# RWKV layer: an earlier gram for the inverse, v turned in 64x64 tiles, a bank for each head's right-hand side

## What was changed

It reorders the layer and deals PSUM banks anew. R is projected ahead of the gate's and value's low-rank products, and V behind the turned gram. VectorE makes the near masks ahead of the keys' other operand (k_ready). v is turned by 64x64 products, copied by VectorE instead of ScalarE; NV gets its own bank and its own scaling for each head. The sums at the ends come from one pair of products over a joint tile of rk and v, and y's first token is written directly, without a copy. ScalarE copies r ahead of tanh_v and the table load. GpSimd scales the bonus' head matrix after the centring, for the next layer.

```diff
-            ORDER = ["x_w", "x_a", "x_w x_a", "x_k", "x_k x_r", "x_r", "x_v", "x_v x_g", "x_g"]
+            ORDER = ["x_w", "x_a", "x_w x_a", "x_k", "x_k x_r", "x_v", "x_v x_g", "x_r", "x_g"]
...
-            K_BANKS, W2_BANKS, A2_BANK, V2_BANK, V_BANK, R_BANK = (1, 2), (3, 4), 5, 6, 3, 4
-            KK_SUMS = psum[:, 5, 400:404]
+            K_BANKS, W2_BANKS, A2_BANK, V2_BANK, V_BANK, R_BANK = (5, 6), (3, 4), 1, 2, 3, 4
+            KK_SUMS = psum[:, 4, 400:404]
             CHAIN, Z_BANKS, GRAM = (7, 0, 1), (2, 3, 4), (5, 6)
-            V_TURNED, NV, ENDS = psum[:, 2, 0:192], psum[:, 2, 192:384], psum[:, 2, 400:416]
+            V_TURNED = (psum[:, 2, 0:64], psum[:, 4, 0:64], psum[:, 2, 64:128])
+            ENDS = psum[:, 6, 400:416]
...
+            def nv_place(n):
+                return psum[:, Z_BANKS[n], 192:256]
...
 # GpSimd
-                        if layer:
-                            gps.wait_ge(*at("bonus_sums", 0))
-                        for m in range(2):
-                            gps.tensor_scalar(heads_rk[:, m], const("heads")[:, m], ve(layer, "r_k")[:, m:m + 1], None, ALU.mult).then_inc(sm["heads_scaled"], 1)
...
                             centre_weights(gps, (layer + 1) % 2, *at("centring", 0))
+                            gps.wait_ge(*at("early_in", 16))
+                            gps.wait_ge(*at("bonus_sums", 1))
+                            scale_heads(layer + 1)
...
 # TensorE: R, then g1, then v2; the sums; the turned gram; V
                         pe.wait_ge(*at("k_squared", 2))
-                        pe.wait_ge(*at("a2_tanh", 2))
+                        pe.wait_ge(*at("r_copied", 1))
...
+                        pe.wait_ge(*at("a2_tanh", 2))
                         pe.wait_ge(*at("b_ready", 2))
-                        pe.wait_ge(*at("kf_ready", 1))
-                        pe.wait_ge(*at("v1_copied", 1))
-                        pe.wait_ge(*at("g1_tanh", 1))
...
                         last.then_inc(sm["turned_made"], 1)
 
+                        for m in range(2):
+                            last = project_half(both(V_BANK)[:, m], we(layer, "W_v"), m, "x_v", "x_v x_g")
+                        last.then_inc(sm["v_made"], 1)
...
                         pe.wait_ge(*at("v_new", 1))
-                        pe.wait_ge(*at("rk_ready", 1))
-                        for j in range(NB):
-                            pe.matmul(V_TURNED[half(1 - j), 0:128], v[:, 0, T * j:T * j + 64], const("centre"), start=True, stop=True)
-                            pe.matmul(V_TURNED[half(1 - j), 128:192], v[:, 1, T * j:T * j + 64], const("centre_low"), start=True, stop=True)
-                        for m in range(2):
-                            pe.matmul(ENDS[:, 4 * m:4 * m + 4].rearrange("p (b t) -> p b t", b=NB), const("heads")[:, m], at_ends(rk[:, m]), start=True, stop=True)
-                            last = pe.matmul(ENDS[:, 8 + 4 * m:12 + 4 * m].rearrange("p (b t) -> p b t", b=NB), const("centre"), at_ends(v[:, m]), start=True, stop=True)
+                        pe.wait_ge(*at("kk_floor", 1))
+                        for h in SYSTEMS:
+                            for j in range(NB):
+                                last = pe.matmul(V_TURNED[h][half(1 - j)], v[rows(h), h // 2, T * j:T * j + 64], const("centre")[rows(h), rows(h)], start=True, stop=True)
                         last.then_inc(sm["v_turned"], 1)
...
                         pe.wait_ge(*at("v_turned_copied", 1))
-                        pe.wait_ge(*at("ends_copied", 1))
                         for n in SYSTEMS:
                             pe.wait_ge(*at("gram_ready", n + 1))
-                            last = square(pe, NV[:, 64 * n:64 * n + 64], lambda j: gram[half(1 - j), n, j, 0], lambda j: v_tokens[half(1 - j), n])
-                        last.then_inc(sm["nv_made"], 1)
+                            square(pe, nv_place(n), lambda j: gram[half(1 - j), n, j, 0], lambda j: v_tokens[half(1 - j), n]).then_inc(sm["nv_made"], 1)
+                        pe.wait_ge(*at("rk_ready", 1))
+                        for j in range(NB):
+                            last = pe.matmul(ENDS[half(j)], const("heads")[half(j), 0, half(j)], rkv[half(j)].rearrange("p (n t) -> p n t", t=T)[:, :, 0:T:T - 1],
+                                             start=True, stop=True)
+                        last.then_inc(sm["ends_made"], 1)
...
 # VectorE
-                        dve.wait_ge(*at("nv_made", 1))
-                        dve.tensor_tensor(turned[:, :, 2], NV.rearrange("p (n t) -> p n t", n=3), spread(rho[:, 1, 0:3], 2, 64), ALU.mult).then_inc(sm["nv_copied"], 1)
...
+                        dve.wait_ge(*at("v_turned", 1))
+                        dve.tensor_copy(v_tokens[:, 0:3:2], psum[:, 2, 0:128].rearrange("p (h c) -> p h c", h=2))
+                        dve.tensor_copy(v_tokens[:, 1], V_TURNED[1]).then_inc(sm["v_turned_copied"], 1)
+                        for n in SYSTEMS:
+                            dve.wait_ge(*at("nv_made", n + 1))
+                            dve.tensor_scalar(turned[:, n, 2], nv_place(n), rho[:, 1, n:n + 1], None, ALU.mult).then_inc(sm["nv_copied"], 1)
...
-                        dve.wait_ge(*at("y_own", 1))
-                        dve.tensor_copy(by_images(y)[:, :, :, 0], by_images(y_own)[:, :, :, 0]).then_inc(sm["y_first"], 1)
+                        dve.wait_ge(*at("y_own", 2))
...
 # ScalarE
+                        act.wait_ge(*at("r_made", 1))
+                        act.activation(r[:, :], both(R_BANK), ACT.Copy).then_inc(sm["r_copied"], 1)
                         act.wait_ge(*at("v2_made", 1))
```

More of the change, by code:

```diff
@@ L941, in build @@
             mixed.update({n: sbuf(rwkv, "mixed_" + n.replace(" ", "_"), C) for n in PAIRS})
-            ORDER = ["x_w", "x_a", "x_w x_a", "x_k", "x_k x_r", "x_r", "x_v", "x_v x_g", "x_g"]
-            r, v, kf, thw, tha, thv, kk, kb, gain = [sbuf(rwkv, n, 2, C) for n in
-                ("r", "v", "k_final", "tanh_w", "tanh_a", "tanh_v", "kk", "kk_a", "k_gain")]
+            ORDER = ["x_w", "x_a", "x_w x_a", "x_k", "x_k x_r", "x_v", "x_v x_g", "x_r", "x_g"]
+            r, kf, thw, tha, thv, kk, kb, gain = [sbuf(rwkv, n, 2, C) for n in
+                ("r", "k_final", "tanh_w", "tanh_a", "tanh_v", "kk", "kk_a", "k_gain")]
             logw, grow, shrink, vd = [sbuf(rwkv, n, 2, C) for n in ("log_decay", "grow", "shrink", "v_difference")]
-            rk, bonus, xg_c, y_own = [sbuf(rwkv, n, 2, C) for n in ("rk", "bonus", "y_gain_gate", "y_own")]
+            rkv = sbuf(rwkv, "rk_and_v", 4 * C)
+            rk, v = [rkv[:, k:k + 2 * C].rearrange("p (m c) -> p m c", m=2) for k in (0, 2 * C)]
+            bonus, xg_c, y_own = [sbuf(rwkv, n, 2, C) for n in ("bonus", "y_gain_gate", "y_own")]
             low_wa, low_v, low_g = [sbuf(rwkv, n, C) for n in ("low_w_a", "low_v", "low_g")]
@@ L961, in build @@
             heads_rk = sbuf(rwkv, "heads_r_k", 2, 128)
-            ends = sbuf(rwkv, "rk_and_v_at_ends", 2, 8)
+            ends = sbuf(rwkv, "v_at_ends", 4, 2)
             derived = sbuf(rwkv, "derived", 5, 2)
@@ L1041, in build @@
             N1_VAR, MEANS_BANK = 7, 6
-            LOW_WA, LOW_V, LOW_G = psum[:, 0, 0:C], psum[:, 0, 256:256 + C], psum[:, 7, 0:C]
-            K_BANKS, W2_BANKS, A2_BANK, V2_BANK, V_BANK, R_BANK = (1, 2), (3, 4), 5, 6, 3, 4
-            KK_SUMS = psum[:, 5, 400:404]
+            LOW_WA, LOW_V, LOW_G = psum[:, 0, 0:C], psum[:, 0, 256:256 + C], psum[:, 2, 264:264 + C]
+            K_BANKS, W2_BANKS, A2_BANK, V2_BANK, V_BANK, R_BANK = (5, 6), (3, 4), 1, 2, 3, 4
+            KK_SUMS = psum[:, 4, 400:404]
             CHAIN, Z_BANKS, GRAM = (7, 0, 1), (2, 3, 4), (5, 6)
-            V_TURNED, NV, ENDS = psum[:, 2, 0:192], psum[:, 2, 192:384], psum[:, 2, 400:416]
+            V_TURNED = (psum[:, 2, 0:64], psum[:, 4, 0:64], psum[:, 2, 64:128])
+            ENDS = psum[:, 6, 400:416]
             Y = (5, 6), (0, 1)
-            G2_BANK, BONUS_BANKS, GN_VAR, O_BANKS = 2, (3, 4), (5, 6), (3, 4)
+            G2_BANK, BONUS_BANKS, GN_VAR, O_BANKS = 4, (2, 3), (5, 6), (2, 3)
             N2_VAR, HID, OUT = 7, (0, 1, 5, 6, 2, 7), (3, 4)
@@ L1060, in half @@
                 return slice(64 * j, 64 * j + 64)
-            def at_ends(ap):
-                return ap.rearrange("p (b t) -> p b t", b=NB)[:, :, 0:T:T - 1]
+            def nv_place(n):
+                return psum[:, Z_BANKS[n], 192:256]
             PER_LAYER = {}
@@ L1068, in build @@
                     (1, "means_made means_copied n1_var n1_log n1_rstd lead1 lead2 tokens0 tokens1 wa1_made w1_tanh a1_copied a2_made v1_made v1_copied "
-                     "v2_made g1_made g1_tanh g1_ready v_made r_made r_copied kk_sums kk_floor rho_ready kb_ready kf_ready v_new v_kept "
-                     "k_ready gram_made v_turned v_turned_copied nv_made nv_copied rk_ready ends_made ends_copied y_own y_first "
```

(78 more changed lines are left out.)

## The program it belongs to

```python
for i in range(6):
    # time_mix on layer_norm(x)
    r, k, v = xr @ W_r, xk @ W_k, xv @ W_v
    v = v + (v_first - v) * sigmoid(v0 + xv @ v1 @ v2)      # layers 1 to 5
    kk = k * k_k;  kk = kk / max(norm(kk), 1e-12)
    k = k * (1 + (a - 1) * k_a)
    def step(S, (r, w, k, v, a, b)):                        # a = -kk, b = kk * a
        S = S * w + (S @ a) outer b + v outer k
        return S, S @ r                                     # y
    y = group_norm_heads(y) + sum(r * k * r_k) * v
    x = x + (y * g) @ W_o
    x = x + relu(mix(layer_norm(x)) @ W_ck) ** 2 @ W_cv
```

## Baseline

| | before |
|---|---|
| time, median of 3 (lowest to highest) | 383.32 us (380.38 to 383.72) |
| the profiled execution's own time | 378.51 us |
| span of the slowest core (core 7); of core 0 | 376.7 us; 365.6 us |
| busy on core 7: PE, DVE, ACT, POOL | 88%, 47%, 45%, 30% |
| mean granted TensorE clock, core 7 | 0.966 |
| L1495, copy y<-y_own, core 7: shortest, longest of 6 | 159 ns, 3590 ns |
| L1495 on core 0: shortest, longest of 6 | 159 ns, 180 ns |

### Profiler output for the unedited kernel

One profiled execution on the slowest core, in us unless ns is written; L12 is line 12 of the kernel. 1 busy time (PEld: TensorE's weight loads), 2 busy tenths in 40 slices (PEclk: granted clock), 3 DMA queues, 4 the chain that ended last, 5 costly groups with the idle time before them and its releaser, 6 DMA issues. The chain is left out here.

```text
span 376.7 us, 9784 instructions; the slowest of 8 cores (365.6 to 376.7 us)
## 1 busy us (share of the span) xinstructions
PE 331.7 (88%) x3961; PEld 272.7 (72%) x3961; DVE 178.6 (47%) x590; ACT 169.1 (45%) x488; POOL 113.4 (30%) x188
## 2 busy tenths in 40 slices
PE   6999688878988989989999699899996998998985
PEld 4676566566765877778778677887786678966985
DVE  3061122371016574665475745764566448542931
ACT  1434431442555543654375244743562447444830
POOL 0000000986002391157027500680076005000820
PEclk9899999986999999999999799999998999999999
DMA  8999999400004800640092005500730000000000
GB/s 178 320 314 329 331 304 302 166 2 0 2 1 129 260 3 2 209 179 2 3 321 68 2 2 206 183 3 2 278 110 3 0 3 3 3 0 2 0 2 14
DMA packets 5771, 39.92 MB, mean 106 GB/s; under 512 B 736, under 2 KB 1376, under 8 KB 3680
## 3 DMA queue, kind: packets, MB, share of 16 engines
q1 hardware_dynamic: 5728, 39.31, 32.0%
HBM read 39.18 MB, written 0.13 MB: 104 GB/s over the span
## 5 line engine op out<-in xcount | busy, mean ns | idle before, releaser
L91 PE MATMUL psum<-zeros 128*128 128x512 bf16 x199 | 55.2, 400 | 4.6 <-PEq L1631 1.7
L91 PEld LDWEIGHTS psum<-zeros 128*128 128x128 bf16 x199 | 19.1, 102 | 20.2 <-issue 7.8
L1156 POOL TENSOR_TENSOR squared<-kk 128x130 f32<-128x130 f32 x12 | 5.8, 484 | 61.4 <-ACT kk L1565 61.4
L677 POOL MEMSET ffn_hn_features<- 128x130 f32 x1 | 0.2, 207 | 63.9 <-POOLq L621 63.9
L1102 ACT ACTIVATE squared<-x 128x130 f32<-128x130 f32 x22 | 5.8, 309 | 24.9 <-DVE x L1545 13.1
L205 POOL TENSOR_TENSOR row_sums<-row_sums 128x384 f32<-128x384 f32 (+4 forms) x30 | 15.0, 500 | 2.4
L1542 DVE TENSOR_TENSOR mix_hidden<-mix_rectified 128x130 f32<-128x130 f32 x36 | 9.3, 295 | 11.0 <-ACT mix_rectified L1630 11.0
L1630 ACT ACTIVATE mix_rectified<-psum 128x130 f32<-128x130 f32 x36 | 9.1, 281 | 12.1 <-PE psum L1390 12.1
L1111 PE MATMUL psum<-z,far_T 64*64 64x64 f32 x144 | 7.2, 236 | 6.3 <-DVE z L1500 5.9
L1617 ACT ACTIVATE squared<-y 128x130 f32<-128x130 f32 x12 | 3.4, 313 | 18.3 <-DVE y L1503 18.1
L1483 DVE TENSOR_TENSOR gram<-psum,consts 128x256 f32<-128x256 f32 x18 | 6.5, 417 | 9.8 <-PE psum L1286 9.8
(11 more groups left out here) (485 smaller groups left out, 1038.5 us busy)
## 6 DMA issues: line engine op xcount, KB each, us to landing
early_weights<-early_dram SPq DMA_DIRECT2D x6, 1743.5 KB, 8.4
late_weights<-late_dram SPq DMA_DIRECT2D x3, 1797.0 KB, 15.1
ffn_weights<-late_dram SPq DMA_DIRECT2D x3, 1797.0 KB, 12.9
tok_weights_then_experts<-experts_dram SPq DMA_DIRECT2D x1, 5388.0 KB, 25.7
ffn_weights<-ffn_dram SPq DMA_DIRECT2D x1, 2757.0 KB, 31.7
tok_weights_then_experts<-tok_dram SPq DMA_DIRECT2D x1, 2304.0 KB, 20.1
tok_weights_then_experts<-tok_dram SPq DMA_DIRECT2D x1, 1536.0 KB, 10.6
relu_weights<-relu_dram SPq DMA_DIRECT2D x1, 1059.0 KB, 24.1
```

Source lines behind the costliest of these rows:

```text
L91: pe.matmul(psum[:, bank, 0:columns], zeros[:, 0:128], zeros[:, 0:columns], start=True, stop=True)
```

## A guess before measuring

The prediction took the six-fold RWKV layer's chain of small operations as the bound, about 36.1 us between layers without stalls. 383.3 - 12 (chain) - 4 (copy's hold-up) = 367 us, range 359 to 376.

## Timing with the edit

The kernel now needs 4.8% less time.

| | before | after |
|---|---|---|
| time, median (lowest to highest), us | 383.52 (380.38 to 385.69) | 364.25 (363.14 to 366.54) |
| span of the profiled execution, slowest core, us | 376.7 | 362.8 |
| spans of all its cores, us | 365.6 to 376.7 | 356.1 to 362.8 |
| a layer's stay, mean of 8 cores (lowest, highest), us | 37.24 (36.12, 38.32) | 34.73 (34.34, 35.04) |

The kernel became faster: the ratio is 0.952, with a 95% interval of 0.938 to 0.966. The ratio leaves out executions that are much longer than a kernel's fastest or have one die slower than the other, as five of seven of the kernel before had in each of two later jobs and none of eight of the kernel after, so medians of all executions are compared as well.

What follows compares the result with a forecast made beforehand.

Steps and rivals of the forecast that it cites:

- a shorter chain in six layers: RWKV layer's chain of small operations across engines: 2.0 us a layer less, or 12 us over six layers.
- a hold-up that goes: VectorE's copy of y_own into y, 3.59 us under GpSimd's multiply, goes; the slowest core loses some 4 us.
- the two parts of the chain: Per layer: 1.3 us from the gram made ahead of V's projection, 0.7 us from turning v and the ends.
- The turning of v: Before the far product: 64x64 products, ends later, right-hand side released head by head; 0.7 us a layer.
- The earlier gram: Gram for the inverse: V projected behind it, r copied before the table load; 1.3 us a layer.
- the floor on the key sums: VectorE's step on the key sums, started at 199.42 us, could start near 198.1 us.
- GpSimd's centring: GpSimd centres weights some 4 us earlier, so its 3.60 us multiply lies over the new PSUM copies and scalings.
- The feared way to slower: New VectorE operations out of PSUM held up to 3.4 us in five layers: 17 us back, 386 us; slower 0.07.

## Afterwards

### Why the prediction was right, and which of its terms were not

The forecast was 367 us, of which 12 us were to come from a shorter chain in six layers and 4 us from a hold-up that goes. Measured were 364.25 us against 383.52. The time lies in the range, and the two causes were the ones forecast, but every single term was off: the hold-up by more than twice, the two parts of the chain in opposite directions. That the sum came within 3 us is in part luck.

**The main cause: about half of the gain is a hold-up of VectorE by GpSimd that is gone.** Before, VectorE copied four elements per partition from SBUF to SBUF for the first tokens of y. It took 0.16 us, or up to 3.59 us if it started while GpSimd ran its 3.60 us multiply of the next layer's weights. A difference of 0.04 us in the starts decided: on core 0 both start at 206.46 and the copy takes 0.16 us, on core 7 the multiply starts at 208.41, the copy at 208.45, and it takes 3.59. With this copy alone moved to ScalarE, the old kernel took 373.58 us instead of 383.85, 10.3 us less, and the longest stay in a layer (the mean time from the first mix of one layer to that of the next, on one core) fell from 38.32 to 36.44 us. By the ratios it is 2.0 (0.4 to 3.5) of 4.8 per cent. The forecast gave it 4 us, from one profiled execution of 378.5 us, less what cores with fewer hold-ups would still need. But it took these 4 us from the median, 383.3. The timed executions went up to 387.4 us, and the slowest core was a different one from execution to execution.

**A hold-up also cost more than its own 3.4 us.** While the copy was held, TensorE ran out of work, and behind that its granted clock fell from 2.4 to 1.2 GHz. Core 7 before, in stretches of 4 us around the copy that starts at 208.45 (busy us of each engine, then the granted clock as a share of 2.4 GHz, which is 0.50 from 212 to 216):

```profile
core 7: us, PE busy (x) PEld busy (x) DVE busy (x) ACT busy (x) POOL busy (x), PEclk, DMA share, GB/s
204.00:208.00 4.00, 4.00 (x111) 3.82 (x109) 1.64 (x6) 2.45 (x11) 3.45 (x8) 1.00 0.02 4
208.00:212.00 4.00, 1.27 (x40) 1.01 (x35) 3.96 (x5) 0.56 (x4) 3.83 (x2) 0.88 0.02 4
212.00:216.00 4.00, 3.79 (x52) 3.37 (x53) 2.32 (x12) 0.62 (x2) 0.63 (x4) 0.50 0.00 0
216.00:220.00 4.00, 4.00 (x27) 3.77 (x27) 2.16 (x8) 1.14 (x4) 0.00 (x0) 0.77 0.00 0
```

In the profiled execution of the kernel before, nine copies were held for 3.1 to 3.6 us, on six cores. Each time TensorE had a gap of 2.5 to 2.95 us and then 3.4 or 6.8 us at 1.2 GHz, and from that first mix to the next it took 40.3 to 41.4 us where the common value is 36.08: 4.2 to 5.3 us for one hold-up. The two of core 7 cost 9.0 us together. Between the first and the last first mix of a core no other fall of the clock is in that trace, none with the copy on ScalarE, and none after the change. A fall without a held VectorE instruction was seen once, in a run with the old turning of v, after TensorE had stood idle for 1.43 us, which speaks for TensorE's idle time as what the clock follows, and not the hold-up as such. How much of the 4.2 to 5.3 us is the clock's was not measured by itself.

The Trainium skill states the mechanism in "SBUF — State Buffer", "Who interferes with whom": VectorE and GpSimd share a pair of ports by an exclusive lock; VectorE needs it in a two-port mode, which a copy can be in, or with two inputs in SBUF while GpSimd reads SBUF; the one that starts first keeps it and the other waits. The traces agree in three cases: the SBUF copy held for 3.59 us, the product with two SBUF inputs for up to 3.59 us, and the product with one input from PSUM not at all (0.22 us for two). No trace shows that the copy runs in a two-port mode.

**The turning of v was under-estimated: 0.7 us a layer forecast, 1.1 measured.** Full 128-row products of v and of the sums at the ends stood ahead of the far product. With 64x64 products for v, the sums put behind, and each head's right-hand side released by itself, the far product came 1.7 us earlier after the first mix, of which 0.6 to 0.7 had been there before. Putting the old turning back (with the hold-up kept away by an input from PSUM) raised the mean stay of the eight cores from 34.66 to 35.77 us and the time from 364.19 to 372.68 us on one chip (371.68 without one execution of 384.94).

**The earlier gram was over-estimated: 1.3 us forecast, 0.5 us measured** (a mean stay of 35.77 instead of 36.26 us when it was added to the old kernel without the hold-up). The step that failed was to stop counting at the floor on the key sums. That floor came 0.86 us earlier, and not 1.3, since r's earlier copy moved GpSimd's product of r under VectorE's product of kk, which then took 680 instead of 411 ns. One more wait that parts them gave 0.28 us a layer back. Then TensorE, in program order, still had the products that project V ahead of the first squaring: on core 7 in layer 2 near's first mask was there at 199.72 us, the squaring started at 200.23, and of 0.86 us 0.59 were left. Putting the projection of V ahead of the gram again cost only 0.24 us a layer (365.92 us). Moving work behind one instruction of a chain moved it ahead of the next.

**GpSimd's centring came about 1 us earlier, not the 4 us that the forecast feared.** Over layers 1 to 4 of the eight cores the multiply starts 16.7 to 18.4 us after the first mix before and 14.0 to 17.1 us after, by the median 16.7 and 15.6. GpSimd was rid of the bonus' head matrix and had r sooner, but in layer 2 on core 7 it then waited 2.72 us for the weights to land, and the multiply came 16.2 us after the first mix. GpSimd's timeline on that core:

```profile
198.85 0.73 POOL L1176 TENSOR_TENSOR rk_and_v<-r,k_final 128x260 f32<-128x260 f32 x1
202.31 1.83 POOL L203 TENSOR_TENSOR row_sums<-ffn_weights 128x768 f32<-128x768 f32 x1 [2.72 <-DMA ffn_weights<-late_dram]
...
208.02 3.60 POOL L209 TENSOR_TENSOR ffn_weights<-ffn_weights,minus_row_means 128x2048 f32<-128x2048 f32 x1
```

**The feared way to slower, operations that read PSUM held under that multiply, does not exist in these traces.** The trace of the kernel before could already have told. On core 0 the multiply ran from 206.46 to 210.08 us, and these additions under it have their usual length (0.21 to 0.23 us for one; 129 of them ran wholly under it on the eight cores):

```profile
206.71 0.49 DVE L1500 TENSOR_TENSOR z<-psum,z 128x64 f32<-128x64 f32 x3
207.44 0.49 DVE L1500 TENSOR_TENSOR z<-psum,z 128x64 f32<-128x64 f32 x3 [0.24 <-PE psum L1111]
```

The likeness that the fear rested on was the wrong one: what counts is where VectorE's inputs lie. A copy from SBUF and products of two SBUF tiles were held; copies, additions and products with an input from PSUM were not. Had the ends kept two SBUF inputs, the fear would have come true by another instruction: that form, with the earlier gram, took 380.08 us.

The sum then stands at 10.3 us for the hold-up, and 1.6 us a layer (0.5 and 1.1) or 9.6 us for the chain: 19.9 us by these, 19.3 measured, against 4 and 12 forecast. The parts rest on jobs on different chips, so the sum is good to a few us only. Mean stays also hold what is left of such hold-ups. The undisturbed stretches from first mix to first mix commonly take 36.14 us in the old kernel with the copy on ScalarE, 35.46 with the earlier gram added and 34.21 after the whole change: 0.68 and 1.25 us, together 1.93. So the chain did become shorter by nearly the 2.0 us a layer that were forecast, though with the two parts sized the other way round, and a part of it is lost again to new hold-ups (last section).

### What to carry to other kernels

When the slowest of eight cores sets the time and their spans differ by 10 us for equal work, look for one instruction whose longest duration is many times its median: here a tiny VectorE copy between SBUF tiles beside a long GpSimd multiply cost as much as the whole restructuring gained. A lower granted clock on the long cores can be what the hold-up brought, and not another cause. Give that operation an input from PSUM, or give it to ScalarE. And follow an instruction that was moved "out of the way" to the next one on its engine that waits: count the gain there, not at the place that it left.

### What the runs showed of the hardware that was not expected

- A VectorE product with two SBUF inputs is held as fully as an SBUF copy: 3.56 us for a pair of products that take 0.15 us each. The same product with one input from PSUM, under the same 3.60 us multiply: 0.22 us for the pair.
- The hold-up goes both ways with products of like length. VectorE's 411 ns (the median) and GpSimd's 457 ns became 680 and 682 ns when they ran together, in every layer and on all eight cores, and were 418 and 458 ns again when parted.
- A held VectorE instruction can bring TensorE's clock down: all nine held copies of the kernel before were followed by 3.4 or 6.8 us at 1.2 GHz, after TensorE had stood idle for 2.5 to 2.95 us.
- It is not all gone after the change. Two other VectorE products with two SBUF inputs now meet GpSimd's first product of the centring: twelve times in the 48 layers of the eight cores they took 1.5 to 2.0 us instead of 0.4, which they never did before. On core 4:

```profile
169.26 1.83 POOL L203 TENSOR_TENSOR row_sums<-late_weights 128x768 f32<-128x768 f32 x1 [1.83 <-DMA late_weights<-late_dram]
169.34 2.03 DVE L1477 SCALAR_TENSOR_TENSOR tanh_v<-tanh_v,v_difference 128x260 f32<-128x260 f32 x1
```

- In layer 0 the product that gates y, with two SBUF inputs, still meets the multiply. On core 1:

```profile
139.63 3.60 POOL L209 TENSOR_TENSOR ffn_weights<-ffn_weights,minus_row_means 128x2048 f32<-128x2048 f32 x1
140.65 2.93 DVE L1532 TENSOR_TENSOR y<-y_gain_gate,rstd 128x130 f32<-128x130 f32 x2
```

The pair takes 0.50 us where the two don't meet. What keeping these apart would bring was not tried.
